# Last stage of a four-layer graph kernel: the last row's sum and combination ahead of the first rank products, second chunks on both bank pairs from the start, six output roots moved

### Which function is being tuned?

```python
def _L2_gnn_ref(X, adj, W, b):
    deg = jnp.clip(jnp.sum(adj, axis=1, keepdims=True) + 1.0, 1.0, None)
    h_neigh = (adj @ X + X) / deg
    out = jax.nn.relu(jnp.concatenate([X, h_neigh], axis=1) @ W + b)
    norm = jnp.linalg.norm(out, axis=1, keepdims=True)
    return out / jnp.maximum(norm, L2_EPS)

def _L3_gnn_ref(input, adj, weight, bias):
    support = input @ weight
    mask = (adj != 0).astype(support.dtype)
    rank = jnp.cumsum(mask, axis=1)
    deg = rank[:, -1:]
    k = jnp.minimum(deg, float(MAX_NEIGH))       # MAX_NEIGH = 100
    pos = rank - (deg - k)
    w = mask * jnp.where(pos > 0, DECAY ** (k - pos), 0.0)   # DECAY = 0.5
    return w @ support + bias

x = _layernorm(x + _L2_gnn_ref(x, adj, ...))
x = _layernorm(x + _L3_gnn_ref(x, adj, ...))
```

### What was edited?

In the last row's schedule the combination moves from unit c + 3 to c, where c is the last pair, and `fin_a` to c; the later steps come one to three units earlier relative to the units. The masks of the first three units, which VectorE did ahead of the last row's sum, now stand behind it, the third one behind `fin_a`. Second chunks, the last row's transpose and its support, and the output rows take the two bank pairs (ACC and PSF) strictly in turn from the start. At the end, the roots and scalings of output rows 0 to 5 move to a point 33 units earlier, and those of row 6 stay near the end, with `out_var` two units ahead of `out_root` (it was two behind).

```diff
--- before.py
+++ after.py
@@ -336,21 +336,24 @@
             due("PE", c - 2, "tpx", k, r)
             due("ACT", c, "tx", k, r)
             due("DVE", c, "sum", k, r)
-            due("PE", c + 3, "comb", k, r)
-            due("DVE", c + 5, "fin_a", k, r)
-            due("ACT", c + 5, "relu", k, r)
-            due("DVE", c + 6, "length", k, r)
-            due("ACT", c + 6, "root", k, r)
-            due("DVE", c + 7, "fin_b1", k, r)
-            due("DVE", c + 8, "fin_b2", k, r)
-            due("ACT", c + 8, "square", k, r)
-            due("DVE", c + 9, "fin_b3", k, r)
-            due("ACT", c + 9, "root", k, r)
-            due("DVE", c + 10, "fin_c", k, r)
-            due("PE", c + 11, "tp", k, r)
-            due("ACT", c + 11, "keep_x", k, r)
-            due("ACT", c + 12, "tt", k, r)
-            due("PE", c + 13, "l3w", k, r)
+            due("DVE", c, "look", 6, 0)
+            due("DVE", c, "look", 6, 1)
+            due("DVE", c, "fin_a", k, r)
+            due("DVE", c, "look", 6, 2)
+            due("PE", c, "comb", k, r)
+            due("ACT", c + 1, "relu", k, r)
+            due("DVE", c + 2, "length", k, r)
+            due("ACT", c + 3, "root", k, r)
+            due("DVE", c + 4, "fin_b1", k, r)
+            due("DVE", c + 5, "fin_b2", k, r)
+            due("ACT", c + 6, "square", k, r)
+            due("DVE", c + 7, "fin_b3", k, r)
+            due("ACT", c + 8, "root", k, r)
+            due("DVE", c + 9, "fin_c", k, r)
+            due("PE", c + 10, "tp", k, r)
+            due("ACT", c + 10, "keep_x", k, r)
+            due("ACT", c + 11, "tt", k, r)
+            due("PE", c + 12, "l3w", k, r)
             due("ACT", c + 13, "s_hi", k, r)
             due("DVE", c + 14, "s_lo", k, r)
     for I in range(NB - 1):
@@ -363,10 +366,13 @@
         due("DVE", c + 8, "out_d", 6, I)
 
     c = n_pairs + (NB - 1) * NPR - 1
-    due("DVE", c + 11, "out_var", 6, NB - 1)
-    due("ACT", c + 9, "out_root", 6, NB - 1)
-    for I in range(NB - 1):
-        due("DVE", c + 14 + 2 * I, "out_scale", 6, I)
+    due("DVE", c + 10, "out_var", 6, NB - 2)
+    due("ACT", c + 12, "out_root", 6, NB - 2)
+    due("DVE", c + 14, "out_scale", 6, NB - 2)
+    due("DVE", c + 10 - NPR, "out_var", 6, NB - 3)
+    due("ACT", c + 12 - NPR, "out_root", 6, NB - 3)
+    for I in range(NB - 2):
+        due("DVE", c + 14 - NPR + 3 * I, "out_scale", 6, I)
     due("DVE", n_all - 3, "out_z", 6, NB - 1)
 
     def steps(engine, c):
@@ -436,18 +442,23 @@
     def s_slot(m):
         return S_top[:] if m == 0 else S[:, G - m, :]
 
-    psf_from = max(c for c in at_c["DVE"] for step, k, r in at_c["DVE"][c] if step == "s_lo") + 1 - n_pairs
-
-    second_bank, bank_before, last_in = {}, {}, {}
-    turn = 0
-    for u in range(-1, NB * NPR):
-        users = [("second", u + 1)] if u + 1 < NB * NPR and chunks_of(u + 1) == 2 else []
-        users += [("rows", I) for step, k, I in (at_c["PE"].get(n_pairs + u, ()) if u >= 0 else ()) if step == "rows"]
-        for user in users:
-            turn = 0 if u + 1 < psf_from else 1 - turn
-            second_bank[user], bank_before[user] = turn, last_in.get(turn)
-            last_in[turn] = user
-    second_bank["rows", NB - 1], bank_before["rows", NB - 1] = 1 - turn, last_in[1 - turn]
+    bank_users = [("comb", 0), ("second", 0)]
+    for u in range(NB * NPR):
+        if u + 1 < NB * NPR and chunks_of(u + 1) == 2:
+            bank_users.append(("second", u + 1))
+        bank_users += [(step, r) for step, k, r in at_c["PE"].get(n_pairs + u, ()) if step in ("tp", "l3w", "rows")]
+    bank_users.append(("rows", NB - 1))
+    second_bank = {user: (n + 1) % 2 for n, user in enumerate(bank_users)}
+    bank_before = {user: bank_users[n - 2] if n > 1 else None for n, user in enumerate(bank_users)}
+
+    def by_chunks(bank):
+        return bank.rearrange("p (q n) -> p q n", q=Q)
+
+    def support_bank(r):
+        return by_chunks(second_banks[second_bank["l3w", r]]) if r == NB - 1 else PSF
+
+    def scaled_rows(r):
+        return slice(0, (NB - 2) * Q) if r == NB - 3 else gs(r)
 
     with nc.Block() as block:
 
@@ -600,7 +611,7 @@
                     nc.scalar.copy(T[:, gs(I), 0, v_of(k)], xr[:]).then_inc(vh_done, 1)
                 elif what == "tt":
                     act.wait_ge(tp_done, tps["tp", k, r])
-                    src = PSF_flat if (k, r) == (5, NB - 1) else PST
+                    src = second_banks[second_bank["tp", r]] if (k, r) == (5, NB - 1) else PST
                     if k == 1:
                         nc.scalar.copy(TT[:], src[0:D, :]).then_inc(tt_done, 1)
                     else:
@@ -616,13 +627,13 @@
                     nc.scalar.copy(TX[0:D, :], PST[0:D, :]).then_inc(tx_done, 1)
                 elif what == "s_hi":
                     act.wait_ge(w_done, NB + r + 1)
-                    top = G - Q * r
+                    top, SU = G - Q * r, support_bank(r)
                     if r == 0:
-                        nc.scalar.activation(S_top[:, 0:D], PSF[:, Q - 1, 0:D], ACT.Copy, scale=SCALE).then_inc(shi_done, 1)
+                        nc.scalar.activation(S_top[:, 0:D], SU[:, Q - 1, 0:D], ACT.Copy, scale=SCALE).then_inc(shi_done, 1)
                     if r == NB - 1:
-                        nc.scalar.activation(S[:, 0, 0:D], PSF[:, 0, D:2 * D], ACT.Copy, scale=SCALE).then_inc(shi_done, 1)
+                        nc.scalar.activation(S[:, 0, 0:D], SU[:, 0, D:2 * D], ACT.Copy, scale=SCALE).then_inc(shi_done, 1)
                     n = Q - 1 if r == 0 else Q
-                    nc.scalar.activation(S[:, top - Q + 1:top - Q + 1 + n, 0:D], PSF[:, 0:n, 0:D], ACT.Copy,
+                    nc.scalar.activation(S[:, top - Q + 1:top - Q + 1 + n, 0:D], SU[:, 0:n, 0:D], ACT.Copy,
                                          scale=SCALE).then_inc(shi_done, 1)
                 elif what == "relu":
                     act.wait_ge(psf_free, psf_put["comb", k, r])
@@ -641,7 +652,7 @@
                     act.wait_ge(rows_used, r + 1)
                     nc.scalar.activation(sq[:], O[:, gs(r), :], ACT.Square).then_inc(sq_done, 1)
                 elif what == "out_root":
-                    out_root(slice(0, r * Q))
+                    out_root(scaled_rows(r))
 
             high_part(0)
             for c in range(n_all):
@@ -807,7 +818,9 @@
             def step(what, k, r):
                 I, u = block_of(k, r, NB), ph(u_slot(k))
                 g = gs(I)
-                if what == "consts":
+                if what == "look":
+                    mask(r)
+                elif what == "consts":
                     consts()
                 elif what == "t_init":
                     operand_parts(r)
@@ -902,16 +915,16 @@
                     dve.wait_ge(psf_free, psf_put["w02", k, r])
                     tt(O[:, g, :], O[:, g, :], over_rows(bias[:, 1, :]), ALU.add).then_inc(res_done, 1)
                 elif what == "s_lo":
-                    top, n = G - Q * r, Q - 1 if r == 0 else Q
+                    top, n, SU = G - Q * r, Q - 1 if r == 0 else Q, support_bank(r)
                     dve.wait_ge(shi_done, r + 2 + (r == NB - 1))
                     if r == 0:
-                        link(stt(S_top[:, D:2 * D], PSF[:, Q - 1, 0:D], SCALE, S_top[:, 0:D].bitcast(f32), ALU.mult,
+                        link(stt(S_top[:, D:2 * D], SU[:, Q - 1, 0:D], SCALE, S_top[:, 0:D].bitcast(f32), ALU.mult,
                                  ALU.subtract))
                     if r == NB - 1:
-                        link(stt(S[:, 0, D:2 * D], PSF[:, 0, D:2 * D], SCALE, S[:, 0, 0:D].bitcast(f32), ALU.mult,
+                        link(stt(S[:, 0, D:2 * D], SU[:, 0, D:2 * D], SCALE, S[:, 0, 0:D].bitcast(f32), ALU.mult,
                                  ALU.subtract))
                     part = slice(top - Q + 1, top - Q + 1 + n)
-                    stt(S[:, part, D:2 * D], PSF[:, 0:n, 0:D], SCALE, S[:, part, 0:D].bitcast(f32), ALU.mult,
+                    stt(S[:, part, D:2 * D], SU[:, 0:n, 0:D], SCALE, S[:, part, 0:D].bitcast(f32), ALU.mult,
                         ALU.subtract).then_inc(s_done, 1)
                     dve.wait_ge(s_done, r + 1)
                     dve.sem_inc(psf_free, 1)
@@ -923,10 +936,10 @@
                     dve.wait_ge(sq_done, squares["out_sq", k, r])
                     out_d(r)
                 elif what == "out_var":
-                    out_var(slice(0, r * Q))
+                    out_var(scaled_rows(r))
                 elif what == "out_scale":
-                    if r == 0:
-                        done = slice(0, (NB - 1) * Q)
+                    if r in (0, NB - 2):
+                        done = scaled_rows(r or NB - 3)
                         rooted()
                         link(nc.vector.reciprocal(RD[:, done], RD[:, done]))
                     out_scale(r)
@@ -961,9 +974,6 @@
                 if c < n_pairs:
                     if c in split_no:
                         split_lo(c)
```

(27 more changed lines are left out.)

### What did one profiled run look like?

One profiled execution on the slowest core, in us unless ns is written; L12 is line 12 of the kernel. 1 busy time (PEld: TensorE's weight loads), 2 busy tenths in 40 slices (PEclk: granted clock), 3 DMA queues, 4 the chain that ended last, 5 costly groups with the idle time before them and its releaser, 6 DMA issues.

```text
span 2910.8 us, 33477 instructions
## 1 busy us (share of the span) xinstructions
PE 2767.7 (95%) x12834; PEld 1739.6 (60%) x12834; DVE 1974.7 (68%) x1982; ACT 1655.1 (57%) x1676; POOL 15.6 (1%) x31
## 2 busy tenths in 40 slices
PE   8999999999999999999999999999886999999997
PEld 3446566775678875788847888543333455455544
DVE  2125366875788876889848899532114799999997
ACT  1125355663567754677725777311004788888887
POOL 0000000000000000000000000000000000000000
PEclk9999999999999999999999999999998999999999
DMA  9999999999999999999999999999998899999996
GB/s 358 415 421 396 398 405 421 404 411 393 421 408 368 376 384 422 419 381 376 377 409 404 384 376 376 398 421 421 421 421 341 325 411 420 421 420 421 420 421 249
DMA packets 160077, 1152.25 MB, mean 396 GB/s; under 512 B 18144, under 2 KB 18384, under 8 KB 20656
## 3 DMA queue, kind: packets, MB, share of 16 engines
q1 hardware_dynamic: 158464, 1147.21, 97.4%
q0 software_dynamic: 1088, 2.48, 0.2%
q10 hardware_dynamic: 368, 0.43, 0.0%
HBM read 1147.95 MB, written 2.10 MB: 395 GB/s over the span
## 4 chain that ended last, share of the span: by engine, by line
PE 76%; DMA 15%; DVE 3%; ACT 3%; issue 2%; SPq 0%; DVEq 0%; ACTq 0%
PE ACC L1041 27%; DMA raw<-in_at 15%; PE ACC L1048 13%; PE ACC L1029 13%; PE ACC L1183 7%; PE PST L1216 7%; PE PSF L1183 3%; ACT Wf L534 2%; DVE M L742 1%; DVE lo L729 1%; PE PSF L1128 1%; DVE M L737 1%; PE PSF L1132 1%; DMA raw<-in_at_tail 1%; PE PSF L1151 1%
## 5 line engine op out<-in xcount | busy, mean ns | idle before, releaser
L729 DVE TENSOR_TENSOR lo<-raw,hi 128x1024 fp32r<-128x1024 f32 x896 | 1048.0, 1220 | 293.3 <-ACT hi L521 288.8
L521 ACT CAST hi<-raw 128x1024 fp32r<-128x1024 f32 x896 | 896.9, 1049 | 496.7 <-issue 253.4
L1041 PE MATMUL ACC<-hi,T 128*128 128x512 f32 x3584 | 892.2, 391 | 12.7 <-ACT hi L521 8.6
L1041 PEld LDWEIGHTS ACC<-hi,T 128*128 128x128 f32 x3584 | 669.4, 188 | 172.9 <-issue 32.9
L1029 PE MATMUL ACC<-raw,XF 128*64 128x512 f32 x2816 | 646.9, 600 | 44.0 <-DMA raw<-in_at 41.6
L534 ACT ACTIVATE Wf<-ACC,w_bias 128x1024 fp32r<-128x1024 f32 x399 | 436.8, 1115 | 105.4 <-PE ACC L1183 84.1
L1048 PE MATMUL ACC<-lo,T 128*128 128x512 f32 x1792 | 483.7, 391 | 2.0 <-DVE lo L729 1.4
L1029 PEld LDWEIGHTS ACC<-raw,XF 128*64 128x64 f32 x2816 | 187.7, 137 | 440.1 <-issue 334.4
L1048 PEld LDWEIGHTS ACC<-lo,T 128*128 128x128 f32 x1792 | 335.2, 188 | 77.7 <-DVE lo L729 9.0
L1216 PE MATMUL PST<-Wf,S 128*128 128x512 f32 x1024 | 336.8, 449 | 0.6 <-ACT Wf L534 0.3
L737 DVE TENSOR_SCALAR M<-raw 128x2048 bf16<-128x2048 f32 (+1 forms) x264 | 313.2, 1188 | 25.1 <-DMA raw<-in_at_tail 25.1
(11 more groups left out here) (177 smaller groups left out, 1085.6 us busy)
## 6 DMA issues: line engine op xcount, KB each, us to landing
raw<-in_at SPq DMA_DIRECT2D x832, 1024.0 KB, 8.9
raw<-in_at_tail SPq DMA_DIRECT2D x256, 1024.0 KB, 10.6
raw<-in_at_tail SPq DMA_DIRECT2D x8, 512.0 KB, 10.0
SV<-in_x_cols SPq DMA_DIRECT2D x8, 256.0 KB, 18.9
out<-O POOLq DMA_DIRECT2D x7, 256.0 KB, 6.5
out<-O ACTq DMA_DIRECT2D x1, 256.0 KB, 2.0
w_sb<-in_w POOLq DMA_DIRECT2D x3, 64.0 KB, 8.4
bias<-in_bias_rows ACTq DMA_DIRECT2D x1, 128.0 KB, 9.3
```

Source lines behind the costliest of these rows:

```text
L521: nc.scalar.copy(hi[:, n % NH, s], raw[:, c % NR, s]).then_inc(hi_done, 1)
L729: tt(lo[:, c % NR, s], raw[:, c % NR, s], hi[:, n % NH, s].bitcast(f32), ALU.subtract).then_inc(lo_done, 1)
L1041: ins = mm(acc[:, part], w, hi[:, n % NH, s, part], start=p.opens and s == 0 and i == 0, stop=False)
```

### How fast was the old version?

| what | value |
|---|---|
| time, median of 3 (range) | 2907.8 us (2906.5 to 2908.22) |
| profiled execution, its time | 2913.75 us |
| its span | 2910.8 us |
| PE busy | 2767.7 us (95%) |
| VectorE (DVE) busy | 1974.7 us (68%) |
| ScalarE (ACT) busy | 1655.1 us (57%) |
| HBM traffic | 1152.25 MB, mean 396 GB/s |
| raw<-in_at_tail issues | 256 of 1 MB, 8 of 0.5 MB |

### Faster or slower?

The edit saved 0.59% of the run time.

| | kernel before | changed kernel |
|---|---|---|
| time, first comparison | 2907.15 us (2905.42 to 2908.22) | 2890.2 us (2885.94 to 2893.08) |
| ratio, 95% interval | | 0.9941 [0.9924, 0.9958] |
| time, beside the experiments | 2910.33 us (2906.84 to 2914.73) | 2888.23 us (2886.36 to 2896.53) |
| ratio, 95% interval | | 0.9929 [0.9909, 0.9948] |
| span of the profiled executions | 2910.8 us | 2883.3 us, second one 2885.3 us |

What follows compares the result with a forecast made beforehand. The last stage was taken as bound by the stream of raw blocks. A head hole smaller by 11 to 15 us and 2 us at the end, less an extra table pair, made 14 of 2907.8 us: 2893 us, range 2885 to 2902.

Steps and rivals of the forecast that it cites:

- the stream of blocks bounds the last stage: Last stage: DMA share 1.01 at 420 GB/s from 2400 to 2480 us, so only stretches where the stream starves can shorten it.
- the wait for the one bank pair of second chunks: Head of the last stage: fifteen units held to 3.7 us each, against 2.5 us from the stream; alternating banks removes the wait.
- only moves its 4 us: Last row's combination, placed ahead of the units: its 4 us are moved, with no gain counted.
- the late sum: Last row's sum waits behind three masks until 2206.24 us, although its pairs ended at 2199.08; no separate gain given.
- 23 us of undone transfers at the head: Between 2220 and 2300 us: about 23 us of transfer undone, expected to shrink to 8 to 12 us, saving 11 to 15.
- 2 us for the moved roots and scalings: End of the last stage: ScalarE's wait for out_var and seven scalings mostly leave; 2 us gained, less the extra table pair.
- The extra pair of table loads: Output roots near the end: one more table pair, put at 2.6 us in the no-gain case.
- The rival: Head: last row's chain, roots and bank turns stall all engines; hole stays 23 us, 2910 us; within 0.2% 0.07, slower 0.02.

### Why was the prediction right in kind and short in size?

**What bounds the stage.** The prediction held that the stream of blocks bounds the last stage, so that only stretches in which it starves can shorten it. That stands. Over eight profiles of seven kernels the time from the first to the last issue of a block follows how late the compute is at its 22nd mask: 90.3 us after the first mask with 693.9 us of issues in the kernel before, 66.4 us with 667.9 and 67.5 us with 668.8 in two profiles of the changed kernel, and the partial kernels between them. The main cause of the gain is that this lag at the head of the last stage shrank, by the second bank pair and by the earlier sum and combination together. Transfers undone between 2199 and 2300 us, that is the time less what the bytes moved would have taken at 421 GB/s, fell from 30.5 to 7.0 us.

**The bank.** The prediction named the wait for the one bank pair of second chunks as the cause of units of 3.7 us. With second chunks on one pair until the last row's support was read, and all else as changed, units were 3.68 us apart again and the kernel took 2900.55 us against 2888.23 us: 12.3 us of the gain need the second pair. (The units held to one pair in the kernel before are 14, by the banks that its trace names; the prediction counted fifteen.)

**The order.** Here a step was wrong. The prediction said that the combination ahead "only moves its 4 us", and it named the late sum but gave it no term. With the last row's order put back the kernel took 2900.02 us, 11.8 us more than the changed one, and the issues took 12.0 us longer. Part of this is the bank again: with the new order, but the second pair joining only with the sixth unit, the kernel took 2894.56 us and the issues 6.4 us longer, so the early combination matters since it frees the second pair. The other 5.6 us were put at nothing. The traces show two things that they can come from. In the kernel before TensorE idled 8.44 us until the sum, behind three masks, had read its bank, and the first rank product stood 23.3 us after the stage's first issue; in the changed kernel it stands 20.0 us after it, with the combination already done while the first blocks were still landing. And in the kernel before the combination stood between units that were already behind, for as long as from 2221.54 to 2227.14 us. How the 5.6 us of issues divide between the two, and what share of them is the clock, was not tried.

The combination ahead pays only if the sum is ahead as well. With the new order and both pairs, but the three masks ahead of the sum again, the kernel took 2896.81 us and the issues 9.6 us longer: TensorE idles 7.8 us in front of the combination, which then runs at 1.2 GHz and takes 7.06 instead of 3.75 us, and the first rank product comes 11.6 us later.

**The clock.** The prediction had no term for TensorE's clock. The kernel before has a granted clock of 0.66 from 2200 to 2220 us, with the 8.44 us of idle time in it, and 0.50 from 2207 to 2215 us. The six rank products of each of its first two units take 2.74 us there, where those of later units take 1.47; the changed kernel has 1.00 in that window in both profiles. What this alone is worth was not tried. The Trainium skill, TensorE: Matmul & The Clock Gate, section "What's actually happening", has the engine throttled by default and released by activity. The combination after the idle time is a case of it in these traces: 0.50 of the clock after 7.82 us without work, against 1.00 when it began 1.37 us after the last pairs. But the place does not settle it: in the kernel with second chunks on one pair the combination began after the same 1.37 us and took 4.6 us, at a clock of 0.79, and with the old order put back it ran between the units in 3.7 us at 1.00, where the kernel before took 5.6.

**The parts overlap.** Against the changed kernel, the old banks cost 13.1 us of issues, the old order 12.0 us and the old roots 2.8 us, 27.9 us in sum, where all three together cost 25.1 us. Seen from the kernel before, the new order on one pair, with the moved roots, brings 12.0 us, and the second pair from the sixth unit in the old order, with the moved roots, 13.1 us; with the roots at 2.8 us that is 9.2 + 10.3 + 2.8 = 22.3 of the 25.1. So each of the two helps alone, and about 3 us need both: only with the early combination is the second pair free for the first five units.

**The size of the hole.** The prediction counted 23 us of undone transfers at the head, from the DMA share, and expected 8 to 12 us to stay. In the rate the hole was 30.5 us: the window from 2240 to 2260 us of before has a share of 0.68 but only 257 of 421 GB/s, which is 0.61. What stayed was 7.0 to 7.9 us. So in the profiles the head gave 22.6 to 23.5 us of stream time where 11 to 15 were forecast. Both errors have the same sign, and they are why 14 us were forecast and 17 to 22 us came; the 5.6 us of the order, which had no term, are among them. But the profiles overstate it: the one profiled execution of before took 2913.75 us, 2 to 7 us above the medians, so part of its 30.5 us may be its own. The range of 2885 to 2902 us held both medians; that the first comparison lies within 3 us of the forecast gain is partly luck, since the second lies 8 us off.

**The end.** The prediction counted 2 us for the moved roots and scalings. With them back in their old place the issues took 2.8 us longer and the median was 4.0 us higher; the intervals of the two ratios overlap. The mechanism is the one named: ScalarE came to the root before VectorE had the variance, waited 3.3 us, and the window had 325 GB/s. The extra pair of table loads, for the separate root of row 6 (counted from 0), cost no more than 1.3 us: the two windows from 2800 to 2840 us have 406 and 408 GB/s. The Trainium skill, ScalarE: Activation LUTs, section "What ACT_TABLE_LOAD costs", puts a switch at about 2.66 us, 1.28 of it the load; by that a root with two switches would take about 5.5 us, an estimate. These traces show the load at 1.28 us, and the root 0.01 us after its end (load at 2213.28, root at 2214.57), so a root with both switches takes 2.8 us; the measurement decides.

**The rival.** The fear was that each root and each turn of the banks would stall all three engines at the new pace, and that nothing would be gained. It is real, but small: TensorE waits 2.11 and 2.15 us for an Exp behind the last row's two roots, and where the transpose and the support take their turns in the second chunks' banks VectorE waits 3.86 and 3.12 us. The last three waits lie in and just ahead of the window that holds 6.1 of the 7.0 us that are left (292 GB/s from 2240 to 2260 us). That they cause all of it was not tried.

**Left open.** Why the profiled spans differ by 27.5 us and the medians by 17 to 22 us is shown only as scatter from run to run; the medians of the kernel before alone ranged from 2907.15 to 2911.41 us in three comparisons. The 5.6 us of the order by itself are not split into the earlier start, the combination's place and the clock.

### What carries over to other kernels?

When a stage is bound by a stream, count what its beginning leaves undone in bytes per time, not in busy share, and follow the lag of the consumer to the point where the slots run full: from there each microsecond of lag is one of the total. Before the first long chain of a new stage, put first what the previous stage's last result waits for, also ahead of work whose data is there already, if that work is not needed yet; and move the whole chain, since the combination ahead without the sum ahead cost 9.6 us here against both ahead. A second buffer brings all that it can only if its previous user is moved ahead as well; test the two apart and expect them to overlap.

### What did the runs show of the hardware that was not expected?

- The DMA share overstates a starved stream. It was 0.68 at 257 GB/s and 0.58 at 201 GB/s, and 1.01 at 421 GB/s; by the rate these are 0.61, 0.48 and 1.
- The same 32 small float32 matmuls, as the trace counts them, took 3.75 us 1.37 us after other work, at a granted clock of 1.00, and 7.06 us after 7.8 us of idle time, at 0.50. The late start was paid twice. After a short idle time the clock was not the same in every trace: the kernel with one pair took 4.6 us for them, at 0.79.
